# Sixteen heads of softmax: the last chunk's maxima go from a TensorE product to the bias of the exponentials

## The chip, the cores and the metric

The program runs on all eight cores of one Trainium2 chip. Every core takes one of the eight sequences of the batch through the whole network, with no exchange between cores. The metric is the device time of the slowest core in microseconds (us).

## What is computed

Four layers stand one behind the other, on a sequence of 128 tokens with 128 features and 16 heads of 8 features each. Cut to what matters:

```python
# layer 0: self attention, cross attention over 77 context tokens, gelu MLP
attn = softmax(einsum("bnhd,bmhd->bhnm", q, k) * SCALE)          # 128 x 128 per head
x = x + gate_sa * (einsum("bhnm,bmhd->bnhd", attn, v) @ sa_proj_w + sa_proj_b)
attn_c = softmax(where(context_mask, -inf, qc @ kc * SCALE))     # 128 x 77 per head
x = x + (attn_c @ vc) @ ca_proj_w + ca_proj_b
x = x + gate_ff * (gelu(ln(x) @ fc1_w + fc1_b) @ fc2_w + fc2_b)
# layer 1: attention in shifted windows of 64 tokens, top-16 cross attention, swiglu
# layer 2: rotary self attention with a mask, cross attention over 77, gelu MLP
# layer 3: prototype attention, router, three experts, sigmoid gate
```

Five of these attentions are a full softmax: SELF and CROSS in layer 0, WINDOW in layer 1, ROPE and CROSS in layer 2. The top-16 attention (TOP) and the prototype attention are written otherwise and are not touched.

## The kernel before

All state of a core stays in its on-chip memory. `PHASES` lists the stages in order: SELF, CROSS, GELU, WINDOW, TOP, GLU, ROPE, CROSS, GELUT, PROTO, EXPERTS. Every engine has its own program, written out by hand: a loop over the stages with calls in a fixed order, and a semaphore for each hand-over. Nothing is scheduled by a planner, so the order of the calls is the order of the work.

In an attention the 16 heads are four chunks of four. The scores of chunk c lie in PSUM bank c (n = 128, 77 or 64 keys per head). The steps of a softmax stage are:

- TensorE (`scores`) writes the scores; in WINDOW the products run for the first two heads of the chunks in `BY_HEAD` first, then for the other two heads, and a chunk outside `BY_HEAD` gets one product per half of the tokens for all its heads at the end (L991).
- VectorE (`maxima`) takes the negated maximum of each row and head of a chunk into `MX`, and sends `max_done`.
- ScalarE (`exps`) takes the exponentials. A chunk in `BY_HEAD` is done head by head with the maximum as bias, four instructions (L683). A chunk that isn't, waits for `sub_done` and is done in one instruction (L687).
- TensorE (`subtract`, L1039) adds the negated maxima of such a chunk to its scores in PSUM by a product of the identity with `MX`, and sends `sub_done`.
- TensorE transposes the exponentials (`transposes`: L1055 for chunks 0 to 2, L1064 for chunk 3 in two halves), VectorE and ScalarE copy them to `PT`, and TensorE multiplies by the values (`values`, L1089, in WINDOW L1081).
- GpSimd adds halves of chunks 0 and 1; VectorE sums chunks 2 and 3 (`total`, L1508) once their `exp_done` has come, then the early ones (L1518), takes reciprocals (L1534) and spreads them over `rsum_wide` (L1536). TensorE turns that (`turn_rsum`, L1097), ScalarE copies the product of the values to `OT` (`copy_o`, L716), VectorE multiplies both into `ONT` (L1545), and TensorE projects it (L1124).

Matmuls of zeros (`idle`, L794) stand at several places of TensorE's program. `BY_HEAD` has chunks 0, 1 and 2 of every kind, so chunk 3 alone goes through `subtract`. The last stage, EXPERTS, is a row of products on TensorE: for each of three experts a bias row (L1180, two records) and two products (L1183, four records).

Of the kernel before, what the change touches and what calls it, by code (L numbers as in the profile page):

```python
# [28 lines left out]
SELF, WINDOW, CROSS, TOP, ROPE, GELU, GLU, GELUT, PROTO, EXPERTS = (  # L29
    "self", "window", "cross", "top", "rope", "gelu", "glu", "gelut", "proto", "experts")  # L30
# [84 lines left out]

BY_HEAD = {SELF: (0, 1, 2), ROPE: (0, 1, 2), WINDOW: (0, 1, 2), CROSS: (0, 1, 2)}


SUMMED_BY_POOL = 2
# [17 lines left out]
def qk_chunks(p):  # L139

    return sum(n for q, n in QK_AT.values() if q == p)
# [43 lines left out]
def build(nc, first, x, ctx_t, tables, rows, key_mask0, key_mask2, self_mask, w_dram, out):  # L185
# [4 lines left out]
    with ctx:  # L190
# [6 lines left out]
        def event(name, kinds, rate=1):  # L197
            return Event(sem(name), kinds, rate)
# [106 lines left out]
        def bank(i, a, b, rows=P):  # L305
            return PS[0:rows, i, a:b]
# [60 lines left out]
        max_done = event("max_done", SOFTMAX, NCH)  # L367
        sub_done = [event(f"sub_done{c}", [kind for kind in SOFTMAX if c not in BY_HEAD[kind]]) for c in range(NCH)]
        exp_done = event("exp_done", SOFTMAX, NCH)
# [52 lines left out]
        def nk(kind):  # L422

            return NC if kind in CTX else WIN if kind == WINDOW else P
# [26 lines left out]
        def exps_of(p, c, a=0, b=None):  # L451

            kind = PHASES[p]
            b = nk(kind) if b is None else b
            if kind == WINDOW:
                return E[:, c, 0:CH // 2, :].rearrange("p i (h k) -> p (i h) k", h=2)[:, :, a:b]
            return (EC if kind in CTX else E)[:, c, :, a:b]
# [161 lines left out]
        def _(act):  # L619
# [52 lines left out]
            def exps(p, c):  # L672
                kind, n = PHASES[p], nk(PHASES[p])

                dst = exps_of(p, c)
                if c in BY_HEAD[kind]:
                    split = c == 0 and kind in SPLIT_FIRST
# [112 lines left out]
        def _(pe):  # L790
            def idle(n, at=IDLE_BANK):

                for _ in range(n):
                    pe.matmul(bank(at, 0, 512), zero_b[:, :].broadcast_to([P, P]),  # L794
                              zero_b[:, :].broadcast_to([P, 512]), start=True, stop=True)
# [190 lines left out]
            def scores_of_heads(p, c, h0, h1):  # L986

                kind, n, lo = PHASES[p], nk(PHASES[p]), 32 * c
                if kind == WINDOW:
                    for at in (0, WIN):  # L990
                        ins = pe.matmul(PS[at:at + WIN, c, h0 * n:h1 * n], QT[lo:lo + 32, at:at + WIN],  # L991
                                        KM[lo:lo + 32, h0:h1, at:at + n], start=True, stop=True, skip_group_check=True)
                    return ins
                return pe.matmul(scores_at(p, c, h0, h1), QT[lo:lo + 32, :], keys_of(p)[lo:lo + 32, h0:h1, 0:n],  # L994
                                 start=kind not in (CROSS, ROPE), stop=True)
# [7 lines left out]
            def scores(p):  # L1003
# [18 lines left out]
                for i, (h0, h1) in enumerate(halves):  # L1022
                    if kind in OWN_KV:
                        pe.wait_ge(km_ready.sem, km_ready.count(p, 2 * (i + 1) // len(halves)))
                    for c in range(first, NCH):
                        if len(halves) == 1 or c in BY_HEAD[kind]:
                            ins = scores_of_heads(p, c, h0, h1)
                            if h1 == CH:
                                ins.then_inc(s_done.sem, 1)
                if len(halves) == 2:  # L1030
                    for c in range(NCH):
                        if c not in BY_HEAD[kind]:
                            scores_of_heads(p, c, 0, CH).then_inc(s_done.sem, 1)

            def subtract(p, c):

                n = nk(PHASES[p])
                pe.wait_ge(max_done.sem, max_done.count(p, c + 1))
                pe.matmul(bank(c, 0, CH * n), ident, MX[:, c, :].unsqueeze(2).broadcast_to([P, CH, n]), start=False,  # L1039
                          stop=True, skip_group_check=True).then_inc(sub_done[c].sem, 1)  # L1040
# [58 lines left out]
            def carry_x(p):  # L1099

                if p == 0:
                    pe.wait_ge(loaded["x"], 16)
                else:
                    pe.wait_ge(x_saved.sem, x_saved.count(p))
                pe.matmul(bank(BY, 0, P), ident, X[:, :], start=True, stop=False)

            def add_bias(p):

                wait_setup(pe, bias_folded, p)
                if out_weight(p) == "co":  # L1110
                    wait_setup(pe, co_read, p)
                pe.matmul(bank(BY, 0, P), ones_f[:, :], row(out_bias(p)), start=False, stop=False)  # L1112
# [77 lines left out]
            for p, kind in enumerate(PHASES):  # L1190
                setup(p)
                idle_bank = BQ if p in QK_AT else IDLE_BANK
                if p:
                    idle(IDLE["norm"].get(p, 0), idle_bank)
                elif kind in NORMED:
                    idle(IDLE["cols"])
                if p in OPENED_EARLY:
                    carry_x(p)
                    add_bias(p)
                if kind in NORMED:  # L1200
                    transpose_xn(p)
                    if qk_chunks(p):
                        add_masks(p)
                    elif p in ROWS_AT and p > 0:
                        gate_products(p)
                    elif p != PROTO_AT:
                        idle(IDLE["modulate"].get(p, 1), idle_bank)
                if kind in HEADS:
                    if qk_chunks(p):
                        first_scores(p)  # L1210
                    project(p)
                    if p in QK_AT:
                        pe.wait_ge(qk_ready, qk_products(p))
                    idle(IDLE["scores"].get(p, 0), 3)
                    if not qk_chunks(p):
                        add_masks(p)
                    scores(p)
                    if p == 0:
                        gate_products(p)
                    if p in ROWS_AT:  # L1220
                        gate_biases(p)
                    if kind in CTX:
                        open_y(p)
                    idle(IDLE["maxima"][kind], BQ)
                    if kind == TOP:

                        steps = (top_a, left_a_ready, top_b, left_b_ready)

                        def search(half, *which):
                            for i in which:  # L1230
                                pe.wait_ge(steps[i].sem, steps[i].count(p, 2 * half))
                                idle(IDLE["search"], BSET)

                        for half in (1, 2, 3):
                            search(half, 0, 1, 2, 3)
                        search(4, 0, 1)
                        transposes(p, 0)
                        search(4, 2, 3)
                        values(p, 0)
                        search(5, 0, 1, 2, 3)  # L1240
                        search(6, 0)
                        transposes(p, 1)
                        search(6, 1, 2)
                        values(p, 1)
                        search(6, 3)
                        search(7, 0, 1, 2, 3)
                        transposes(p, 2)
                        search(8, 0, 1, 2)
                        transposes(p, 3)
                        values(p, 2)  # L1250
                    else:
                        transposes(p, 0)
                        idle(IDLE["exps"].get(kind, 0), BQ)
                        if 2 not in BY_HEAD[kind]:
                            subtract(p, 2)
                        if kind == SELF:
                            subtract(p, 3)
                        transposes(p, 1)
                        if kind != SELF:
                            subtract(p, 3)  # L1260
                        if kind != CROSS:
                            carry_x(p)
                        transposes(p, 2)
                        values(p, 0)
                        transposes(p, 3)
                        if kind != CROSS and out_bias(p) is not None:
                            add_bias(p)
                        values(p, 1)
                        values(p, 2)
                    values(p, 3)  # L1270
                    turn_rsum(p)
                    idle(IDLE["turned"])
                    project_out(p)
                if kind in MLPS:
                    mlp(p)
                if kind == PROTO:
                    proto()
                if kind == EXPERTS:
                    experts()
# [480 lines left out]
```

## Time and profile before

| | us |
|---|---|
| median of three runs | 122.57 (122.33 to 122.58) |
| the profiled execution, its own time | 122.55 |
| its span on the slowest core (core 7) | 120.8 |
| spans of the eight cores | 120.6, 120.7, 120.6, 117.9, 118.0, 117.8, 120.7, 120.8 |
| mean granted TensorE clock of the cores (share of 2.4 GHz) | 0.964, 0.962, 0.967, 0.982, 0.980, 0.982, 0.965, 0.966 |
| busy on core 7: TensorE, VectorE, ScalarE, GpSimd | 112.2, 74.7, 59.9, 31.5 |

The span runs from the first to the last instruction; 1.8 us of the execution's time lie around it. PE is TensorE's matmul pipe, PEld its weight load, DVE is VectorE, ACT is ScalarE, POOL is GpSimd. A float32 matmul leaves two records. The end of a matmul in the trace is modelled and overlaps the next one, so a group's time is a little longer than what it holds the engine for. All rows here are of core 7 unless another is named.

### The profile page before, as it was taken

How to read it: one execution, taken by the hardware profiler on the slowest of the kernel's cores; microseconds unless marked ns; L12 is line 12 of the kernel's file. 1: busy time of each engine (PE TensorE's matmuls, PEld its weight loads, DVE VectorE, ACT ScalarE, POOL GpSimd, SP SyncE). 2: the span in 40 equal slices, each digit the busy share in tenths (PEclk: the TensorE clock that was granted, in tenths of full speed). 3: DMA queues.
4: the chain of work that ended last, by engine and by line, in shares of the span. 5: the costliest groups of instructions: out<-in, count | busy, mean ns of one | idle time of the engine just before them, and what ended most of it. 6: DMA issues, size and time to landing. Idle time of an engine off the chain costs nothing.

```text
span 120.8 us, 2262 instructions; the slowest of 8 cores (117.8 to 120.8 us)
## 1 busy us (share of the span) xinstructions
PE 112.2 (93%) x806; PEld 70.8 (59%) x806; DVE 74.7 (62%) x294; ACT 59.9 (50%) x180; POOL 31.5 (26%) x57
## 2 busy tenths in 40 slices
PE   7999999989999999999998999998999999989990
PEld 2364565455674466553444794645576758879770
DVE  6436965766353784589997485569748756243322
ACT  5505950285548682045665535738604845647300
POOL 4100953030101075106873301108530201100000
PEclk9999999999999999999999999999999999999655
DMA  4796999983000000000000000000000000000000
GB/s 104 156 283 195 305 327 340 348 302 144 5 0 0 0 0 0 5 0 0 3 0 3 5 0 0 0 0 0 5 0 0 0 0 3 5 3 0 0 0 22
DMA packets 2174, 7.74 MB, mean 64 GB/s; under 512 B 753, under 2 KB 1521, under 8 KB 1777
## 3 DMA queue, kind: packets, MB, share of 16 engines
q1 hardware_dynamic: 2018, 7.53, 19.9%
q8 instruction: 6, 0.10, 0.3%
q10 hardware_dynamic: 144, 0.07, 0.2%
q14 instruction: 6, 0.05, 0.2%
HBM read 7.53 MB, written 0.07 MB: 63 GB/s over the span
## 4 chain that ended last, share of the span: by engine, by line
PE 78%; DVE 11%; ACT 6%; issue 2%; POOL 1%; DVEq 0%; POOLq 0%
PE PS L794 15%; PE PS L1055 5%; PE PS L1149 4%; PE PS L1089 4%; PE PS L994 4%; PE PS L812 3%; ACT E L683 3%; PE PS L1183 3%; PE PS L1039 3%; PE PS L1141 3%; PE PS L1133 3%; PE PS L984 2%; PE PS L1124 2%; PE PS L1064 2%; DVE MX L1452 2%; PE PS L1112 2%
## 5 line engine op out<-in xcount | busy, mean ns | idle before, releaser
L794 PE MATMUL PS<-zero_b 128*128 128x512 bf16 x99 | 30.5, 416 | 0.9 <-POOL zero_b L508 0.9
L794 PEld LDWEIGHTS PS<-zero_b 128*128 128x128 bf16 x99 | 10.5, 115 | 10.3 <-issue 5.2
L518 POOL TENSOR_TENSOR rstd<-var_eps,minus_half 128x1 f32<-128x1 f32 x10 | 5.5, 551 | 34.0 <-DVE var_eps L1303 34.0
L683 ACT ACTIVATE E<-PS,MX 128x128 f32<-128x128 f32 (+1 forms) x36 | 9.4, 367 | 4.3 <-DVE MX L1446 3.1
L628 ACT ACT_TABLE_LOAD x8 | 10.3, 1283 | 0.1
L1452 DVE TENSOR_REDUCE MX<-PS 128x4 f32<-128x308 f32 (+2 forms) x18 | 8.7, 531 | 1.8 <-PE PS L994 0.7
L633 ACT ACTIVATE X<-PS 128x128 f32<-128x128 f32 x9 | 2.5, 278 | 11.2 <-DVE stats L1299 11.2
L576 POOL TENSOR_TENSOR HS<-E 128x256 f32<-128x256 f32 (+1 forms) x6 | 3.8, 635 | 16.2 <-ACT E L683 16.2
L683 ACT ACTIVATE EC<-PS,MX 128x77 f32<-128x77 f32 x24 | 5.4, 357 | 4.9 <-DVE MX L1452 4.9
L1310 DVE TENSOR_SCALAR XN<-X,mean_var,rstd 128x128 f32<-128x128 f32 x10 | 3.5, 347 | 6.9 <-POOL rstd L518 6.9
L1503 DVE COPY PT<-PS 128x512 f32<-128x512 f32 (+2 forms) x10 | 6.3, 630 | 1.7 <-PE PS L1055 1.7
L639 ACT ACTIVATE QT<-PS,FIRST 128x128 f32<-128x128 f32 x4 | 1.5, 368 | 11.2 <-PE PS L932 6.2
L1299 DVE BATCH_NORM_STATS2 stats<-PS 128x6 f32<-128x128 f32 x9 | 2.7, 299 | 6.9 <-PE PS L1124 3.7
L1055 PE MATMUL PS<-FIRST,E 128*128 128x128 f32 x30 | 5.0, 282 | 0.8 <-ACT E L683 0.8
L1055 PE MATMUL PS<-FIRST,EC 128*77 128x128 f32 x36 | 5.4, 277 | 0.4 <-ACT EC L683 0.4
L1328 DVE TENSOR_SCALAR HT<-PS,PRM 128x128 f32<-128x128 f32 (+2 forms) x9 | 3.5, 394 | 3.6 <-PE PS L921 3.3
L1055 PEld LDWEIGHTS PS<-FIRST,EC 128*77 128x77 f32 x36 | 4.3, 147 | 2.2 <-ACT EC L683 1.5
L565 POOL TENSOR_SCALAR taken<-left_b 128x308 f32<-128x308 f32 (+1 forms) x4 | 3.5, 881 | 6.8 <-DVE left_b L1478 6.8
L700 ACT ACTIVATE E<-PS,MX 128x77 f32<-128x77 f32 x16 | 4.3, 322 | 1.8 <-DVE left_a L1466 1.8
L1055 PEld LDWEIGHTS PS<-FIRST,E 128*128 128x128 f32 x30 | 3.3, 141 | 3.2 <-ACT E L683 2.6
L1089 PE MATMUL PS<-PT,VC 77*32 77x128 f32 x96 | 4.7, 282 | 0.5 <-ACT PT L707 0.5
L707 ACT ACTIVATE PT<-PS 77x512 f32<-77x512 f32 (+2 forms) x8 | 4.5, 568 | 0.9 <-PE PS L1055 0.8
(249 smaller groups left out, 248.6 us busy)
## 6 DMA issues: line engine op xcount, KB each, us to landing
W<-in_w SPq DMA_DIRECT2D x1, 2052.5 KB, 22.1
W<-in_w SPq DMA_DIRECT2D x1, 1920.0 KB, 12.7
W<-in_w SPq DMA_DIRECT2D x1, 1600.0 KB, 18.0
W<-in_w SPq DMA_DIRECT2D x1, 832.0 KB, 6.7
W<-in_w SPq DMA_DIRECT2D x1, 256.0 KB, 4.8
W<-in_w SPq DMA_DIRECT2D x1, 192.0 KB, 4.4
W<-in_w SPq DMA_DIRECT2D x1, 128.0 KB, 2.3
TABLES<-in_tables SPq DMA_DIRECT2D x1, 128.0 KB, 12.6
```

The source lines that it names most:

```text
L518: pool.tensor_tensor(rstd[:, :], var_eps[:, :], minus_half[:, :], ALU.pow).then_inc(rstd_done.sem, 1)
L628: act.activation(table_probe[:, 3 + p:4 + p], table_probe[:, 0:1], func)
L683: ins = act.activation(dst[:, j, :], scores_at(p, c, j, j + 1), ACT.Exp, bias=MX[:, c, j:j + 1])
L700: ins = act.activation(E1[:, c, j, :], bank(c, j * NC, j * NC + NC), ACT.Exp, bias=MX[:, c, j:j + 1])
L707: act.activation(dst, src, ACT.Copy).then_inc(pt_ready[c].sem, 1)
L794: pe.matmul(bank(at, 0, 512), zero_b[:, :].broadcast_to([P, P]), zero_b[:, :].broadcast_to([P, 512]), start=True, stop=True)
L994: return pe.matmul(scores_at(p, c, h0, h1), QT[lo:lo + 32, :], keys_of(p)[lo:lo + 32, h0:h1, 0:n], start=kind not in (CROSS, ROPE), stop=True)
L1055: ins = pe.transpose(bank(c, j * P, j * P + P, n), src[:, c, j, 0:n], ident)
L1089: ins = pe.matmul(PS[32 * j:32 * j + 32, BO, 0:P], values_of(vals, c, j)[0:n, :], PT[0:n, c, j, :], start=start, stop=stop, skip_group_che ...
L1149: return pe.matmul(hidden_block(j), wt, src, start=start, stop=stop)
L1452: dve.tensor_reduce(MX[:, c, :], bank(c, 0, CH * n).rearrange("p (h k) -> p h k", h=CH), AX.X, ALU.max, negate=True).then_inc(max_done.sem, 1)
L1503: dve.tensor_copy(dst, src).then_inc(pt_ready[c].sem, 1)
```

## The change

Chunk 3 joins `BY_HEAD` for all four kinds, and the calls of `subtract` go.

```diff
-BY_HEAD = {SELF: (0, 1, 2), ROPE: (0, 1, 2), WINDOW: (0, 1, 2), CROSS: (0, 1, 2)}
+BY_HEAD = {SELF: (0, 1, 2, 3), ROPE: (0, 1, 2, 3), WINDOW: (0, 1, 2, 3), CROSS: (0, 1, 2, 3)}
...
                         transposes(p, 0)
                         idle(IDLE["exps"].get(kind, 0), BQ)
-                        if 2 not in BY_HEAD[kind]:
-                            subtract(p, 2)
-                        if kind == SELF:
-                            subtract(p, 3)
                         transposes(p, 1)
-                        if kind != SELF:
-                            subtract(p, 3)
                         if kind != CROSS:
                             carry_x(p)
                         transposes(p, 2)
```

In `exps`, chunk 3 now waits for `max_done` in place of `sub_done` and takes four instructions in place of one.

TensorE in the SELF stage, from the gate biases (L913, L916) to the transposes of chunk 2. L1055 are the transposes of the exponentials `E`, L1105 carries the residual `X` into its bank:

```order
 L913 MATMUL PS<-ROWS,ones_f 128x256
 L916 MATMUL PS<-W,FIRST 1x128
-L1055 MATMUL PS<-FIRST,E 128x128 x4
-L1039 MATMUL PS<-MX,FIRST 128x512
-L1055 MATMUL PS<-FIRST,E 128x128 x4
+L1055 MATMUL PS<-FIRST,E 128x128 x8
 L1105 MATMUL PS<-X,FIRST 128x128
 L1055 MATMUL PS<-FIRST,E 128x128 x4
```

The product between the transposes of chunk 0 and of chunk 1 is gone, and nothing else of the order moved. In the CROSS, WINDOW and ROPE stages it stood one place later, between chunk 1 and what follows.

TensorE in the WINDOW stage, where the scores (L991) are taken from the masked keys `KM` and the queries `QT`; `zero_b` is an idle matmul:

```order
 L948 MATMUL PS<-W,HT 64x64 x4
 L794 MATMUL PS<-zero_b 128x512
-L991 MATMUL PS<-KM,QT 64x128 x12
-L991 MATMUL PS<-KM,QT 64x256 x2
+L991 MATMUL PS<-KM,QT 64x128 x16
 L913 MATMUL PS<-ROWS,ones_f 128x384
```

Chunk 3's two wide score products have become four narrow ones, two of which stand ahead of the second halves of the other chunks.

ScalarE in the first CROSS stage, from the copy of the queries (L639) to the copies of the transposed exponentials (L707, L712):

```order
 L639 ACTIVATE QT<-PS,FIRST 128x128
-L683 ACTIVATE EC<-PS,MX 128x77 x12
-L687 ACTIVATE EC<-PS 128x4x77
+L683 ACTIVATE EC<-PS,MX 128x77 x16
 L707 ACTIVATE PT<-PS 77x512
 L712 ACTIVATE PT<-PS 77x256 x2
```

One exponential of four heads has become four of one head, in the same place. The other four softmax stages have the same difference at their own widths.

## Rows read from the trace of the kernel before

**Rows 1.** The page: busy time, granted clock, chain, one group (busy, mean ns | idle).

```profile
PE 112.2 (93%) x806; PEld 70.8 (59%) x806; DVE 74.7 (62%) x294; ACT 59.9 (50%) x180; POOL 31.5 (26%) x57
...
PEclk9999999999999999999999999999999999999655
...
PE 78%; DVE 11%; ACT 6%; issue 2%; POOL 1%; DVEq 0%; POOLq 0%
...
L683 ACT ACTIVATE EC<-PS,MX 128x77 f32<-128x77 f32 x24 | 5.4, 357 | 4.9 <-DVE MX L1452 4.9
```

**Rows 2.** The cores: span, mean granted clock.

```profile
core 3: 117.9 us, clock 0.982
...
core 7: 120.8 us, clock 0.966
```

**Rows 3.** Timeline, SELF: start us, us, engine, line, out<-in, count, [idle <-releaser].

```profile
11.52 2.77 ACT L683 ACTIVATE E<-PS,MX 128x128 f32<-128x128 f32 x10 [0.22 <-DVE MX L1449]
...
13.33 1.13 PE L1039 MATMUL PS<-MX,FIRST 128*128 128x512 f32 x2 [0.27 <-DVE MX L1452]
...
14.49 0.60 ACT L687 ACTIVATE E<-PS 128x512 f32<-128x512 f32 x1 [0.20 <-PE PS L1039]
...
15.84 0.66 PE L1064 MATMUL PS<-FIRST,E 128*128 128x128 f32 x4
...
16.93 0.23 DVE L1536 COPY rsum_wide<-rsum 128x128 f32<-128x128 f32 x1
...
17.63 0.33 PE L1097 MATMUL PS<-FIRST,rsum_wide 128*128 128x128 f32 x1
...
18.08 0.29 DVE L1545 TENSOR_TENSOR ONT<-PS,OT 128x128 f32<-128x128 f32 x1 [0.92 <-ACT OT L716]
```

**Rows 4.** Timeline of the ROPE stage.

```profile
81.03 2.77 ACT L683 ACTIVATE E<-PS,MX 128x128 f32<-128x128 f32 x10 [0.26 <-DVE MX L1449]
...
85.28 0.66 PE L1064 MATMUL PS<-FIRST,E 128*128 128x128 f32 x4
...
86.43 0.23 DVE L1536 COPY rsum_wide<-rsum 128x128 f32<-128x128 f32 x1
...
87.25 0.29 DVE L1545 TENSOR_TENSOR ONT<-PS,OT 128x128 f32<-128x128 f32 x1 [0.59 <-ACT OT L716]
```

**Rows 5.** Timeline of the first CROSS stage.

```profile
23.85 2.70 ACT L683 ACTIVATE EC<-PS,MX 128x77 f32<-128x77 f32 x12 [1.39 <-DVE MX L1452]
...
27.64 0.66 PE L1064 MATMUL PS<-FIRST,EC 128*77 128x128 f32 x4
...
28.80 0.23 DVE L1536 COPY rsum_wide<-rsum 128x128 f32<-128x128 f32 x1
...
29.61 0.29 DVE L1545 TENSOR_TENSOR ONT<-PS,OT 128x128 f32<-128x128 f32 x1 [0.58 <-ACT OT L716]
```

**Rows 6.** Timeline of the WINDOW stage.

```profile
40.20 0.80 PE L991 MATMUL PS<-KM,QT 32*64 32x128 f32 x28
...
41.36 2.57 ACT L683 ACTIVATE E<-PS,MX 128x64 f32<-128x64 f32 x12 [0.80 <-DVE MX L1452]
...
43.44 0.60 PE L1039 MATMUL PS<-MX,FIRST 128*128 128x256 f32 x2
...
44.80 0.44 PE L1064 MATMUL PS<-FIRST,E 128*128 128x128 f32 x2
```

**Rows 7.** Timeline of the EXPERTS stage, core 7, bias rows of the second and third expert.

```profile
114.02 0.79 PE L1180 MATMUL PS<-BEO,ones_f 1*128 1x128 f32 x2
...
115.89 0.79 PE L1180 MATMUL PS<-BEO,ones_f 1*128 1x128 f32 x2
```

**Rows 8.** The same stage on core 3, bias rows of the first and second expert.

```profile
111.15 0.48 PE L1180 MATMUL PS<-BEO,ones_f 1*128 1x128 f32 x2
...
112.21 0.48 PE L1180 MATMUL PS<-BEO,ones_f 1*128 1x128 f32 x2
```

**Rows 9.** Stretch of core 7: busy PE, PEld, DVE, ACT, POOL; granted clock; DMA.

```profile
112.50:113.00 0.50, 0.50 (x3) 0.30 (x3) 0.00 (x0) 0.27 (x2) 0.00 (x0) 0.67 0.00 0
```

## The prediction

> **What bounds the kernel now.** I read the page first: TensorE is busy for 93% of the span and holds 78% of the chain that ended last, and no other engine is over 62% [rows 1]. Work taken off TensorE can therefore pay, but only where TensorE's order is what the next step waits for. So I then read the timeline of each softmax stage, from the exponentials of chunk 3 to `ONT`. Two chains run side by side there and meet in `ONT`. One is TensorE's: transposes of chunk 3 (L1064), values, then `OT`. The other is VectorE's: sum of chunk 2, copy of a transposed chunk, sum of chunk 3, early sums, reciprocal, `rsum_wide`, and then its turn on TensorE. The second starts when chunk 2's exponentials are done, which this change does not touch, so it caps what each stage can gain. Last I read the cores and the clock near the end, since the slowest core sets the metric [rows 2, 7 to 9].
>
> **What the change removes.** Five products of the maxima go (L1039). In SELF the row shows 1.13 us for one, in WINDOW, where it is narrower, 0.60 us [rows 3, 6], but what counts is when L1064 can start. **What it adds.** ScalarE takes chunk 3 in four steps. A single one takes about 0.36 us [rows 1], and ten heads in SELF take 2.77 us, which is a step of (2.77 - 0.36)/9 = 0.27 us from one to the next, so four more heads end 1.07 us after chunk 2's. In CROSS the step is (2.70 - 0.36)/11 = 0.21 us, in WINDOW (2.57 - 0.36)/11 = 0.20 us [rows 3, 5, 6].
>
> **SELF.** Chunk 2's exponentials end at 11.52 + 2.77 = 14.29, so chunk 3's end at 15.36; in the row L687 ends at 15.09, 0.27 us sooner, after its wait for L1039 [rows 3]. But TensorE is released: the transposes of chunk 1 no longer stand behind 1.13 us of L1039, those of chunk 2 can start at 14.31, the values of chunk 0 follow by about 15.1, and L1064 then waits only for the exponentials, until 15.38 in place of 15.84. That is 0.46 us on TensorE's chain, and `OT` moves with it. VectorE's chain: `rsum_wide` ends at 16.93 + 0.23 = 17.16; with 0.05 us to start the turn, 0.33 us for it and 0.10 us to `ONT`, `ONT` can't start before 17.64, where it starts at 18.08 now [rows 3]. The smaller of the two counts: **0.44 us**.
>
> **ROPE.** The exponentials end at 83.80 + 1.07 = 84.87, L1064 can start at 84.89 in place of 85.28: 0.39 us. But `rsum_wide` ends at 86.66, and 86.66 + 0.05 + 0.33 + 0.10 = 87.14 against 87.25 now [rows 4]. VectorE's chain is next late and leaves **0.11 us**.
>
> **CROSS, twice.** Chunk 2 ends at 26.55, chunk 3 by heads at 26.55 + 0.85 = 27.40. TensorE's own order (four transposes from 26.57, of which each holds the engine for some 0.11 us of the 0.66 us that four take to their end, then chunk 0's values and the gaps around them, an estimated 0.5 us) reaches L1064 at about 27.51 in place of 27.64: 0.13 us. `rsum_wide` ends at 29.03, so `ONT` can start at 29.51 in place of 29.61 [rows 5]: **0.10 us**. The second CROSS stage repeats the pattern within 0.01 us: another **0.10 us**.
>
> **WINDOW.** Chunk 2 ends at 43.93, chunk 3 by heads at 43.93 + 0.81 = 44.74; L1064 starts at 44.76 in place of 44.80 [rows 6]: **0.04 us**. VectorE's sum of chunk 3 waits some 0.1 us longer, in a chain that has more slack than that here. Chunk 3's narrow score products now stand ahead of the second halves of the others. The trace doesn't show them in that place. The 28 records of the scores take 0.80 us, 0.03 us each [rows 6]; four more of them ahead of chunk 0's maxima cost at most 0.11 us, and if they run beside the other chunks, each of which uses its own 32 rows, nothing. I take nothing, since 0.03 us is far below half of the 0.30 us that a record of L1039 takes there at twice the width [rows 6], so the chunks already overlap; the other end takes 0.11 us off the sum.
>
> The sum is 0.44 + 0.11 + 0.10 + 0.10 + 0.04 = **0.79 us**. ScalarE's fifteen more instructions cost nothing else: its next work in each stage is the copy of chunk 2, whose place on ScalarE is hidden by TensorE's transposes and values. If that cover were gone, each stage would lose the 0.27 us that chunk 3 now ends later in SELF.
>
> **A rule beside it.** The Trainium skill, "ScalarE: Activation LUTs", section "What ACT_TABLE_LOAD costs", gives 280 ns plus 0.833 ns per element for an activation with a pointer bias, and an overlap of about 93 ns between two. At 128 elements that is an estimated step of 0.29 us where the row has 0.27. Chunk 3 would end 0.11 us later; SELF's term would be about 0.35, ROPE's stays 0.11 because VectorE bounds it, and the sum would be 0.70. The trace has the duration, so the row decides.
>
> **The end of the span.** TensorE's granted clock is 1.00 (2.4 GHz) on core 7 until it falls to 0.50 (1.2 GHz): the half microsecond from 112.5 has 0.67 [rows 9]. The engine is busy all through that half microsecond. On core 7 an expert takes 115.89 - 114.02 = 1.87 us, at 1.2 GHz; on core 3, still at 2.4 GHz, 112.21 - 111.15 = 1.06 us [rows 7, 8]. So a microsecond of this work costs 0.77 us more at the lower level, and that is most of why core 3 spans 117.9 us and core 7 120.8 us [rows 2]. If the fall on the slow cores stays at the time at which it came here, 0.79 us more of the work passes before it, which saves 0.79 x 0.77 = 0.61 us. If it moves with the work, it saves nothing: these are the two ends. I take the first, because the fall is not tied to one place of the work: core 3 is ahead of core 7 in the work and its clock falls later. The forecast is 0.79 + 0.61 = **1.40 us** of the profiled span of 120.8 and time of 122.55, 121.15 us; the median of 122.57 is 0.02 us over that run, so the predicted time is 121.2 us, with 120.8 to 121.6 for this case alone.
>
> **Rivals.** *The fall moves with the work*: only 0.79 us is gained, 121.8 us. For it speaks that the clock of cores 3 and 7 falls in the same stage. *The gain mostly doesn't arrive*: VectorE's chain shows no slack in ROPE and CROSS, and if SELF's is no better than theirs (0.1 us, because `rsum_wide` itself moves with the longer ScalarE queue) five stages give 0.4 us, 122.2 us. *Nothing measurable*, 122.5 us: the score order in WINDOW takes back 0.1, and chunk 3 by heads delays VectorE's sum in SELF and ROPE by the 0.27 us that L687 ended sooner. *Slower, by the clock in the middle*: TensorE now waits where it computed, and the WINDOW stage is the thinnest, since L1039 was 0.60 us there between waits [rows 6] and all that replaces it is waiting. If the clock falls on a core at the transposes of WINDOW, each microsecond of TensorE's path at 1.2 GHz costs 0.77 us, so from 1.40/0.77 = 1.8 us of such path on a late core the change loses. With 4.7 us, about up to the norm of the next stage, it costs 3.6 us less some 1.5 us for the waits that don't stretch: 2.1 us, and 122.57 - 1.40 + 2.1 = 123.3 us. Against it: the granted clock is in its top tenth in all slices but the last three [rows 1], and a core like core 3 has 2.9 us to spare. The Trainium skill, "TensorE: Matmul & The Clock Gate", section "What's actually happening", says that "the default state is throttled, and activity releases the throttle", which is this rival's ground. *The change doesn't do what it says* is ruled out: the order shows all five products gone.
>
> **How the numbers follow.** Chances: the forecast 0.50, the fall moving with the work 0.20, most of it not arriving 0.10, nothing measurable 0.07, slower by the clock 0.13. About 0.2% (0.25 us) is what a measurement of this kernel can tell from no change. Faster by more than that is the first three, 0.80; within it 0.07; slower 0.13. The range of 8 in 10 starts at 120.8, the forecast's own lower end (SELF and ROPE each better by 0.1 us, times 1.77), and reaches to 122.4, which takes in the first three and leaves out the slower case and about half of the unmeasurable one.
>
> **What would show it.** Right: L1064 starts at about 15.4 in SELF, and `ONT` follows `rsum_wide`'s turn there; in CROSS and ROPE `ONT` is released by the turn and no longer by `OT`, with gains of about 0.1 us; WINDOW hardly changes; the products of PROTO start 0.8 us sooner after the start of the projections in SELF; and more of EXPERTS runs at 1.00. Wrong: a granted clock below 1.00 anywhere between 8 and 105 us on the slowest core; `rsum_wide` later than 5.6 us after chunk 0's second half starts in SELF (17.16 - 11.52); or the fall of the clock at the same product of EXPERTS as before on all cores.

## The result and the profile after

| | before | after |
|---|---|---|
| median of four runs, us | 122.56 (122.33 to 122.58) | 121.45 (121.28 to 121.52) |
| ratio to before | 1 | 0.9912 (0.9895 to 0.9929) |
| profiled execution, us | 122.55 | 121.52 |
| its span on the slowest core, us | 120.8 (core 7) | 119.7 (core 2) |

The changed kernel is 1.1 us faster; 121.2 us was forecast, in a range of 120.8 to 122.4. In the changed kernel every line of the code behind the removed calls has a number that is 6 lower (`ONT` is L1539, `rsum_wide` L1530, the shared bias product still L1112).

The page of the kernel after, core 2, against [rows 1]: busy times, granted clock in 40 slices, chain, the exponentials of CROSS.

```profile
PE 109.1 (91%) x791; PEld 68.7 (57%) x800; DVE 75.0 (63%) x294; ACT 61.5 (51%) x195; POOL 31.5 (26%) x57
...
PEclk9999999999999965699999999999999999999997
...
PE 69%; DVE 14%; ACT 11%; issue 2%; POOL 1%; DVEq 0%; POOLq 0%
...
L683 ACT ACTIVATE EC<-PS,MX 128x77 f32<-128x77 f32 x32 | 7.1, 375 | 4.9 <-DVE MX L1446 4.9
```

TensorE is 3.1 us less busy and its share of the chain falls from 78% to 69%; ScalarE and VectorE take over, since TensorE now waits for the exponentials. But the clock has moved too: the low slices are no longer the last three but three in the middle. This core is not like the others. The cores of the kernel after, span and mean granted clock:

```profile
core 0: 117.8 us, clock 0.993
core 1: 119.4 us, clock 0.968
core 2: 119.7 us, clock 0.964
core 3: 119.5 us, clock 0.968
...
core 7: 119.6 us, clock 0.965
```

There are now three kinds of core, and the windows of the granted clock tell them apart. Core 1 falls late, as the slow cores did before [rows 9]; the granted clock stands behind the five busy times. Core 1 of the kernel after:

```profile
111.00:111.50 0.50, 0.50 (x4) 0.38 (x3) 0.16 (x1) 0.50 (x3) 0.00 (x0) 1.00 0.00 0
111.50:112.00 0.50, 0.50 (x4) 0.38 (x4) 0.00 (x0) 0.10 (x1) 0.00 (x0) 0.73 0.00 0
```

Core 2 of the kernel after, in WINDOW, at the norm behind it, and through EXPERTS:

```profile
42.00:42.50 0.50, 0.50 (x4) 0.35 (x4) 0.50 (x2) 0.50 (x5) 0.36 (x1) 1.00 0.00 0
42.50:43.00 0.50, 0.34 (x3) 0.20 (x2) 0.43 (x2) 0.50 (x4) 0.31 (x1) 0.87 0.00 0
49.00:49.50 0.50, 0.50 (x4) 0.26 (x3) 0.28 (x2) 0.22 (x1) 0.11 (x1) 0.50 0.00 0
49.50:50.00 0.50, 0.50 (x5) 0.19 (x2) 0.00 (x0) 0.00 (x0) 0.44 (x1) 0.80 0.00 0
110.00:116.00 6.00, 5.96 (x42) 4.91 (x40) 2.42 (x13) 3.02 (x11) 0.00 (x0) 1.00 0.00 0
```

A mean of 0.87 in the half microsecond from 42.5 means 1.00 for 0.37 us of it and 0.50 for the rest. So its clock falls to 1.2 GHz at 42.5 + 0.37 = 42.87 us, stays there for 6.8 us, and does not fall in EXPERTS at all. Cores 2, 5 and 7 do this, cores 1, 3, 4 and 6 fall late, and core 0 falls only behind its last expert's products.

Where the time went, stage by stage: from the start of `ONT` in one softmax stage to the start of `ONT` in the next, in us. The first column starts at SELF's first projection (L934), the last ends at PROTO's first score product (L1154).

| | to SELF | CROSS | WINDOW | TOP | ROPE | CROSS | PROTO | sum |
|---|---|---|---|---|---|---|---|---|
| before, core 7 | 9.76 | 11.54 | 17.30 | 19.59 | 20.74 | 10.78 | 9.00 | 98.72 |
| after, core 1 | 9.33 | 11.45 | 17.30 | 19.59 | 20.64 | 10.70 | 9.00 | 98.01 |
| after, core 2 | 9.32 | 11.44 | 18.98 | 20.47 | 20.65 | 10.70 | 9.00 | 100.56 |

Core 1 gains 0.71 us of work. Core 2 gains the same in SELF, CROSS and ROPE and loses 1.68 us in WINDOW and 0.88 us behind it.

SELF in the kernel after, core 1, timeline in the form of [rows 3]:

```profile
11.06 3.81 ACT L683 ACTIVATE E<-PS,MX 128x128 f32<-128x128 f32 x14 [0.22 <-DVE MX L1443]
...
14.92 0.66 PE L1064 MATMUL PS<-FIRST,E 128*128 128x128 f32 x4
...
16.46 0.23 DVE L1530 COPY rsum_wide<-rsum 128x128 f32<-128x128 f32 x1
...
16.74 0.33 PE L1097 MATMUL PS<-FIRST,rsum_wide 128*128 128x128 f32 x1
...
16.85 0.28 ACT L716 ACTIVATE OT<-PS 128x128 f32<-128x128 f32 x1 [0.80 <-PE PS L1089]
...
17.18 0.29 DVE L1539 TENSOR_TENSOR ONT<-PS,OT 128x128 f32<-128x128 f32 x1 [0.49 <-ACT OT L716]
```

Counted from the start of the exponentials, L1064 starts at 3.86 us where it was 4.32, and `ONT` at 6.12 where it was 6.56 [rows 3]. `rsum_wide` starts at 5.40 and was 5.41: VectorE's chain has not moved. The turn ends at 17.07, `OT` at 17.13 and `ONT` starts at 17.18, so both chains now end within 0.06 us of each other, with `OT` the last.

### The profile page after: what moved, and what is told of

It reads as the page before. It is cut to its first block, busy times and chain, and to the rows that moved or that the text cites. A ratio compares the mean times of both kernels' runs of the same rounds, so it can differ in the third digit from the quotient of the medians.

```text
span 119.7 us, 2256 instructions; the slowest of 8 cores (117.8 to 119.7 us)
## 1 busy us (share of the span) xinstructions
PE 109.1 (91%) x791; PEld 68.7 (57%) x800; DVE 75.0 (63%) x294; ACT 61.5 (51%) x195; POOL 31.5 (26%) x57
## 3 DMA queue, kind: packets, MB, share of 16 engines
q1 hardware_dynamic: 2018, 7.53, 20.6%
HBM read 7.53 MB, written 0.07 MB: 63 GB/s over the span
## 4 chain that ended last, share of the span: by engine, by line
PE 69%; DVE 14%; ACT 11%; issue 2%; POOL 1%; DVEq 0%; POOLq 0%
PE PS L794 14%; ACT EC L683 5%; ACT E L683 4%; PE PS L1149 4%; PE PS L994 4%; PE PS L1089 3%; PE PS L812 3%; PE PS L1141 3%; PE PS L1133 3%; DVE MX L1446 3%; PE PS L1055 3%; PE PS L1124 2%; PE PS L1112 2%; PE PS L1064 2%; PE PS L1081 2%
## 5 line engine op out<-in xcount | busy, mean ns | idle before, releaser
L794 PE MATMUL PS<-zero_b 128*128 128x512 bf16 x90 | 28.0, 413 | 1.6 <-POOL zero_b L508 0.9
L683 ACT ACTIVATE E<-PS,MX 128x128 f32<-128x128 f32 (+1 forms) x48 | 12.3, 381 | 4.3 <-DVE MX L1440 3.1
L683 ACT ACTIVATE EC<-PS,MX 128x77 f32<-128x77 f32 x32 | 7.1, 375 | 4.9 <-DVE MX L1446 4.9
L639 ACT ACTIVATE QT<-PS,FIRST 128x128 f32<-128x128 f32 x4 | 1.5, 368 | 11.0 <-PE PS L932 6.8
L1055 PE MATMUL PS<-FIRST,E 128*128 128x128 f32 x30 | 5.4, 295 | 1.7 <-ACT E L683 1.7
L1055 PE MATMUL PS<-FIRST,EC 128*77 128x128 f32 x36 | 5.6, 281 | 0.8 <-ACT EC L683 0.8
L1055 PEld LDWEIGHTS PS<-FIRST,EC 128*77 128x77 f32 x36 | 4.1, 147 | 2.7 <-ACT EC L683 2.0
L1055 PEld LDWEIGHTS PS<-FIRST,E 128*128 128x128 f32 x30 | 3.1, 141 | 4.3 <-ACT E L683 4.3
L707 ACT ACTIVATE PT<-PS 77x512 f32<-77x512 f32 (+2 forms) x8 | 4.8, 595 | 0.3 <-PE PS L1055 0.3
```

The costliest lines, as they stand in the source:

```text
L683: ins = act.activation(dst[:, j, :], scores_at(p, c, j, j + 1), ACT.Exp, bias=MX[:, c, j:j + 1])
L707: act.activation(dst, src, ACT.Copy).then_inc(pt_ready[c].sem, 1)
L1055: ins = pe.transpose(bank(c, j * P, j * P + P, n), src[:, c, j, 0:n], ident)
```

## The experiments

Each stands beside runs of the kernel before on the same chip, with a median of 122.5 us in every case. Of these 37 executions one took 120.59 us, with no core over 118.8 us, and one 125.84 us. The experiments ask four things: whether the parts add up, what a late fall of the clock adds, what makes the clock fall in the middle, and which chain caps each stage.

### SELF alone

```diff
-BY_HEAD = {SELF: (0, 1, 2), ...}
+BY_HEAD = {SELF: (0, 1, 2, 3), ...}      # the other three kinds as before
```

> Only SELF takes its fourth chunk by heads; ROPE, WINDOW and both CROSS stages keep the product L1039. My theory: ONT of SELF comes 0.44 us sooner, no other stage changes, and the clock falls in EXPERTS at about the time it fell before (111.6 to 113.6 us), so that 0.44 us more of the work is at 2.4 GHz: 0.44 x 1.77 = 0.78 us, a time of 121.8 us. Rival (the fall moves with the work): 0.44 us alone, 122.1 us. No fall of the clock in the middle by either.

Measured: 121.73 us (121.55 to 121.80), ratio 0.9934 (0.9921 to 0.9948), 0.80 us less than before. SELF is 9.32 us long, 0.44 to 0.45 less than before, and all other stages are as before. So a gain of 0.44 us of work was worth 0.80 us of time, and 0.44 x 1.77 = 0.78. That is what a late fall gives that keeps its time while the work moves; the rival's 122.1 us lies outside the runs.

### All but WINDOW

```diff
-BY_HEAD = {..., WINDOW: (0, 1, 2, 3), ...}
+BY_HEAD = {..., WINDOW: (0, 1, 2), ...}      # the other three kinds as in the changed kernel
```

> SELF, ROPE and both CROSS stages by heads, WINDOW keeps its product L1039. My theory: the fall of the clock near 43 us that three cores of the changed kernel show comes from WINDOW's missing product, so no core falls there; the products of PROTO start 0.7 us sooner after SELF's projections than before (98.0 us in place of 98.7), the slowest core ends at about 119.4 us and the time is 121.2 us. Rival (the fall near 43 us comes from the earlier stages moving the work, not from WINDOW's own change): at least one core falls there again, QK is 2.5 us late on it, and the time is 121.4 us or more.

Measured: 121.20 us (121.14 to 121.24), ratio 0.9894 (0.9880 to 0.9907), and no core of the profiled execution falls in the middle. Work up to PROTO is 97.97 us, as short as with WINDOW's part: that part brings no shorter path.

### WINDOW alone

```diff
-BY_HEAD = {..., WINDOW: (0, 1, 2), ...}
+BY_HEAD = {..., WINDOW: (0, 1, 2, 3), ...}      # the other three kinds as before
```

> Only WINDOW takes its fourth chunk by heads. My theory: ONT of WINDOW within 0.03 us of before, nothing gained on the path, and on some cores the clock falls at 43 to 44 us and comes back some 7 us later, 2.5 us lost there; the time is 122.3 to 123.2 us. Rival (the fall needs the earlier stages' change too): the clock is at 2.4 GHz in the middle on all cores and the time is 122.6 us.

Measured: 122.54 us (122.41 to 122.68), no change. But cores 3 and 7 fall in the middle. The cores of this kernel:

```profile
core 0: 118.0 us, clock 0.985
core 1: 120.7 us, clock 0.967
core 2: 117.8 us, clock 0.984
core 3: 120.9 us, clock 0.965
```

The windows of its core 3 in WINDOW, with the granted clock behind the busy times:

```profile
43.50:44.00 0.50, 0.34 (x4) 0.20 (x2) 0.43 (x3) 0.50 (x5) 0.22 (x1) 1.00 0.00 0
44.00:44.50 0.50, 0.50 (x6) 0.26 (x6) 0.50 (x2) 0.50 (x4) 0.50 (x1) 0.52 0.00 0
```

The fall in the middle thus comes from WINDOW's own change and needs none of the others. It costs core 3 about 2.5 us (101.2 us of work in place of 98.7), and still core 3 ends within 0.2 us of core 1, which falls late instead. That is why the time of the whole kernel hardly shows it.

### The two halves of WINDOW's change

The first has chunk 3's scores wide again and its exponentials by head; the second keeps the product of the maxima in WINDOW and has only the narrow scores. The second computes something else: its output is not the reference's, and why is not shown. Its instructions and their widths are the ones wanted.

```diff
# wide_scores
-                        if len(halves) == 1 or c in BY_HEAD[kind]:
+                        if len(halves) == 1 or c < 3:
-                        if c not in BY_HEAD[kind]:
+                        if c == 3:
# narrow_scores: all but WINDOW, and
-                        if len(halves) == 1 or c in BY_HEAD[kind]:
+                        if len(halves) == 1 or c in BY_HEAD[kind] or kind == WINDOW:
-                        if c not in BY_HEAD[kind]:
+                        if c not in BY_HEAD[kind] and kind != WINDOW:
```

> The changed kernel, but chunk 3's scores in WINDOW are again two wide products behind all the others, while its exponentials stay head by head. My theory: the fall of the clock in WINDOW comes from the waits that stand where the product of the maxima was, so some cores still fall there and lose about 2.5 us, and the time stays at 121.4 us; the wide scores give WINDOW back its 0.04 us (17.27 us in place of 17.31 from ONT to ONT). Rival: the new order of the score products starves the array; then no core falls in the middle and the time is 121.2 us, as it is without WINDOW's change.

> The other half of WINDOW's change alone: the changed kernel, but in WINDOW chunk 3 keeps the product of the maxima and its one exponential, and only its scores are taken in the new narrow order. My theory: no core's clock falls in the middle, 121.2 us, and WINDOW is 0.00 to 0.05 us longer than with the old order (17.30 to 17.35 us). Rival (the order of the scores matters for the clock): falls in the middle and 121.4 us.

Measured: wide scores 121.34 us (121.23 to 121.53), narrow scores 121.38 us (121.14 to 121.39). The times don't separate the two, the traces do. With wide scores and no product of the maxima core 1 falls in WINDOW; with narrow scores and the product kept no core does. Core 1 with wide scores, windows:

```profile
42.50:43.00 0.50, 0.41 (x2) 0.28 (x2) 0.43 (x2) 0.50 (x5) 0.43 (x1) 0.63 0.00 0
```

Core 2 with narrow scores, the same view:

```profile
42.50:43.00 0.50, 0.50 (x6) 0.43 (x4) 0.44 (x2) 0.35 (x2) 0.30 (x1) 1.00 0.00 0
43.00:43.50 0.50, 0.50 (x10) 0.32 (x8) 0.50 (x3) 0.44 (x2) 0.50 (x1) 1.00 0.00 0
```

So the order of the scores isn't needed for the fall. One core against none would be thin, as the cores of one execution differ. But the traces also show which cores fall: it goes with when a core starts. In us from its first instruction to its first projection in SELF (L934):

| kernel | cores that fall in WINDOW | the other cores |
|---|---|---|
| changed | 7.53, 7.56, 7.62 | 7.09, 7.38, 7.85, 7.98, 8.30 |
| wide scores | 7.45 | 7.29, then 7.89 to 8.34 |
| changed, 128 rows (below) | 7.66 | 6.96 to 7.30, then 7.70 to 7.96 |
| VectorE's sum left out (below) | 7.43, 7.47 | 6.82 to 7.25, then 8.29, 8.34 |
| narrow scores | none | 6.89, 7.16, 7.56, 7.58, 7.59, 7.73, 7.86, 8.00 |
| two idle products, 128 rows (below) | none | 7.05, 7.15, 7.62, 7.66, then 7.86 to 8.22 |
| two idle products (below) | none | 7.05 to 7.29, then 7.86 to 8.16 |
| all but WINDOW | none | 6.69 to 7.40, then 7.75 to 8.11 |

Without the product of the maxima all seven cores that start between 7.43 and 7.66 us fall, and no other. With the product kept, three cores that start in that stretch don't fall, though the scores are narrow. So it is the missing product that lets the clock fall, and only on a core that reaches WINDOW at a certain time. (In WINDOW alone, where SELF and CROSS are 0.53 us longer, the two that fall start at 7.90 and 8.12.) The traces of the last two kernels have no core in that stretch and can't tell.

WINDOW is 17.29 to 17.33 us long in both on the undisturbed cores: the expected 0.04 us from the wide scores didn't come. Why, the timeline says. In the kernel before, core 7, GpSimd's product of the bias rows with the gates (L531) and TensorE's load for the projection's bias rows (L1112):

```profile
43.97 0.99 POOL L531 TENSOR_TENSOR ROWS<-ROWS,GATES 1x384 f32<-1x384 f32 x1 [0.33 <-DVE ROWS L1368]
...
45.16 0.29 PEld L1112 LDWEIGHTS PS<-ROWS,ones_f 1*128 1x128 f32 x2 [0.17 <-POOL ROWS L531]
```

In the kernel after, core 3, with the scores and the transposes of chunk 3:

```profile
39.34 0.69 PE L991 MATMUL PS<-KM,QT 32*64 32x128 f32 x32
...
43.10 0.99 POOL L531 TENSOR_TENSOR ROWS<-ROWS,GATES 1x384 f32<-1x384 f32 x1 [0.33 <-DVE ROWS L1362]
...
43.94 0.44 PE L1064 MATMUL PS<-FIRST,E 128*128 128x128 f32 x2
...
44.31 0.29 PEld L1112 LDWEIGHTS PS<-ROWS,ones_f 1*128 1x128 f32 x2 [0.17 <-POOL ROWS L531]
```

L1064 starts 4.60 us after the scores in both kernels ([rows 6] for before), so it has gained nothing itself. And in both L1112 waits for GpSimd, 4.96 and 4.97 us after the scores began, and the values of chunks 1 to 3 stand behind it. Nothing that L1064 could gain can pass that wait.

### Two idle products in WINDOW

```diff
-        "exps": {WINDOW: 1, ROPE: 1}
+        "exps": {WINDOW: 2, ROPE: 1}
...
                         transposes(p, 1)
+                        if kind == WINDOW:
+                            idle(1, BQ)
```

> The changed kernel with two matmuls of zeros more in WINDOW, one ahead of the transposes of chunk 1 and one behind them, where the engine waits for exponentials. My theory: the clock stays at 2.4 GHz near 43 us on all cores, ONT of WINDOW moves by under 0.05 us, the slowest core is then set by the fall in EXPERTS, 119.4 us or a little less, and the time is 121.2 us, 0.25 us under the changed kernel. Rival 1 (the matmuls of zeros delay the transposes, 0.2 us each): 0.2 to 0.4 us more in WINDOW, 121.5 us. Rival 2 (matmuls of zeros don't hold the clock): falls near 43 us as in the changed kernel, 121.45 us.

Measured: 121.24 us (121.16 to 121.30), ratio 0.9898 (0.9883 to 0.9913). No core of the profiled execution falls in the middle, but none of them starts between 7.43 and 7.66 us either. WINDOW is still 17.29 to 17.31 us long, so the two products fit into the waits. The gain of 0.2 us over the changed kernel agrees with leaving WINDOW out, but the ratios' intervals overlap; the clear case comes below, with 128 rows.

### Products over 128 rows

In PROTO and EXPERTS eight products (16 records) have operands of 77 rows. This one sets the three buffers to zero at the start and lets the products run over all 128; the values don't change. First the kernel before with it, then the kernel with the two idle products, then the changed kernel without them, and a control that only sets the buffers to zero.

```diff
+            pool.memset(PWT[:, :], 0.0).then_inc(consts_ready, 1)
+            pool.memset(VWR[:, :], 0.0).then_inc(consts_ready, 1)
+            pool.memset(VWH[:, :, :], 0.0).then_inc(consts_ready, 1)
...
-                wt = VWH[0:NC, j, :] if part == 1 else ...
-                src = (HT[:, :], PWT[0:NC, :], ...)[part]
+                wt = VWH[:, j, :] if part == 1 else ...
+                src = (HT[:, :], PWT[:, :], ...)[part]
```

> The kernel before, with the products of the prototype values in PROTO and EXPERTS (L1149's second half, L1167) over all 128 rows of the array in place of 77: the 51 further rows of weights and of the moving operand are zeroed once at the start by GpSimd, so the results and the number of columns stay. My theory: the late fall of the clock depends on how much of the array the products of this stage use, so the clock falls later or not at all before the last product; the slowest core ends about 3 us sooner, like the cores whose fall came late, span 117.8 us in place of 120.8, time 119.7 us. Rival (only the time that the engine is busy counts, which stays the same): the fall stays at 111.6 to 113.6 us and the time at 122.5 us.

> The changed kernel with both: the two matmuls of zeros in WINDOW, and the products of PROTO and EXPERTS over 128 rows. My theory: neither fall of the clock is left, the products of PROTO start 98.0 us after SELF's projections and the slowest core ends 0.7 us before that of the last kernel, span about 117.2 us, time 119.0 us. Rival: the fall in EXPERTS stays, the slowest core ends at 119.3 us and the time is 121.2 us.

> The changed kernel with the products of PROTO and EXPERTS over 128 rows, and without the two idle matmuls in WINDOW. If the fall in WINDOW is independent of what happens in PROTO, a core that falls there loses 2.5 us with no late fall to escape: 117.4 + 2.5 = 119.9 us of span, a time of 121.7 us, slower than the changed kernel. Rival (the fall in WINDOW needs something that the wide products or the zeroing at the start also change): 119.5 us, as with the idle matmuls.

> The kernel before with only the three buffers set to zero by GpSimd at the start, and the products still over 77 rows: a control for the gain of the products over 128 rows. My theory (what holds the clock is the number of rows that the products use): late falls as in the kernel before and 122.5 us. Rival (the zeroing at the start shifts the work or the clock): 120.0 us, as with 128 rows.

| kernel | us | ratio to before |
|---|---|---|
| before, 128 rows | 120.02 (119.92 to 120.31) | 0.9799 (0.9783 to 0.9815) |
| changed, two idle products, 128 rows | 119.48 (119.31 to 119.58) | 0.9749 (0.9735 to 0.9764) |
| changed, 128 rows | 121.37 (119.42 to 121.49) | 0.982 (0.9646 to 0.9993) |
| before, buffers set to zero alone | 122.42 (119.87 to 122.64) | |

In the kernel before, the late falls are of two kinds: five cores fall at 111.6 to 112.7 us and span 120.6 us or more, three at 113.1 to 113.6 and span 118. With 128 rows the first kind is gone, with the work unchanged (98.7 us up to PROTO); four cores still fall at 113.4 to 114.5. The cores span 117.0 to 118.1 us in place of 117.8 to 120.8. The windows of its core 0, at the time where core 1 of the kernel before fell:

```profile
111.50:112.00 0.50, 0.50 (x4) 0.38 (x4) 0.26 (x2) 0.50 (x4) 0.00 (x0) 1.00 0.00 0
112.00:112.50 0.50, 0.50 (x4) 0.38 (x5) 0.00 (x0) 0.23 (x2) 0.00 (x0) 1.00 0.00 0
```

The control seems weak at first: three of its four runs are at 122.4 to 122.6 us, but the profiled one is at 119.87 with no such fall either. The start times say why. With products over 77 rows and the work of the kernel before, all seven cores that start at 7.77 us or later fall at 111.6 to 112.7 us (five in the kernel before, two with WINDOW alone), and no core that starts by 7.58 us falls before 113.1. In the control's trace no core starts later than 7.58. With 128 rows three cores start at 7.76 to 7.93, and none of them falls before 118.3. The kernels with 0.7 us or more less work say the same: with 77 rows and no fall in WINDOW every core that starts at 7.05 to 8.00 us falls by 112.1, with 128 rows none before 115.1. With the control's other three runs at the old time, it is thus the rows and not the zeroing that moves the fall.

The third line is the price of the fall in WINDOW with nothing left to hide it. Its ratio has a wide interval because its runs lie in two groups. Five of six runs are at 121.2 to 121.5 us and one at 119.42, and the two idle products bring five of five to 119.3 to 119.6, with two cores of the trace starting at 7.62 and 7.66 us and not falling. The cores of the third kernel:

```profile
core 3: 117.6 us, clock 1.000
core 4: 116.8 us, clock 1.000
core 5: 119.6 us, clock 0.965
core 6: 117.4 us, clock 0.991
```

One core out of eight falls (0.56 in the half microsecond from 43.0), spans 2.0 us more than the next and sets the metric. I had expected 121.7 us. The kernel of the second line is the fastest of all.

### VectorE's sum of chunk 3 left out

```diff
+                if c == 3 and PHASES[p] in (ROPE, CROSS):
+                    dve.tensor_scalar(totals[:, c, :], MX[:, c, :], 0.0, 64.0, ALU.mult, ALU.add).then_inc(dve_total.sem, 1)
+                    return
```

> The changed kernel with VectorE's sum of chunk 3 in ROPE and both CROSS stages left out: a constant stands in its place (four elements), so the output is not the reference's. It asks whether VectorE's chain caps these stages, as the prediction has it. My theory: with 0.5 us (ROPE) and 0.3 us (CROSS) off that chain, TensorE's chain is the later one and ONT comes 0.39 us sooner in ROPE than in the kernel before (0.10 in the changed kernel) and 0.13 us sooner in CROSS (0.09 in the changed kernel). Rival (TensorE's chain is the later one already): no change against the changed kernel, 0.10 and 0.09 us.

The sums of chunk 3 in ROPE and CROSS are left out, with a constant in their place. It ran once, at 121.01 us. Measured by stage, the undisturbed cores: ROPE 20.40 us where the changed kernel has 20.64, the two CROSS 11.43 and 10.68 where it has 11.45 and 10.70. ROPE gains 0.34 us over the kernel before, nearly the 0.39 us of TensorE's chain: there VectorE's chain is the cap. In CROSS nothing more comes. The timeline of the first CROSS on core 2 of this kernel has `rsum_wide` done at 27.20 and its turn on TensorE only at 27.55, behind the values of chunks 1 to 3:

```profile
26.62 1.01 PE L1089 MATMUL PS<-PT,VC 77*32 77x128 f32 x24
...
26.97 0.23 DVE L1533 COPY rsum_wide<-rsum 128x128 f32<-128x128 f32 x1
27.55 0.33 PE L1097 MATMUL PS<-FIRST,rsum_wide 128*128 128x128 f32 x1
27.67 0.28 ACT L716 ACTIVATE OT<-PS 128x128 f32<-128x128 f32 x1 [0.51 <-PE PS L1089]
```

## Why the prediction held, and where it did not

**SELF.** Right to 0.01 us: 0.44 us forecast, 0.44 to 0.45 measured. TensorE's chain gained the 0.46 us worked out, and `ONT` comes 0.49 us after the end of `rsum_wide`, where 0.48 was forecast.

**ROPE.** 0.11 us forecast, 0.10 measured, and VectorE's chain is what caps it. The row has the releaser that was forecast, the turn; core 1 of the kernel after:

```profile
85.45 0.23 DVE L1530 COPY rsum_wide<-rsum 128x128 f32<-128x128 f32 x1
...
86.17 0.29 DVE L1539 TENSOR_TENSOR ONT<-PS,OT 128x128 f32<-128x128 f32 x1 [0.49 <-PE PS L1097]
```

**CROSS.** 0.10 us each forecast, 0.08 or 0.09 each measured. The size is right, the cap isn't: I took VectorE's chain (0.10) over TensorE's (0.13). With VectorE's shortened nothing more came, and `ONT` is still released by `OT`, not by the turn. So TensorE's chain is the cap. Core 1 of the kernel after, whose exponentials start at 22.95:

```profile
25.71 0.66 PE L1055 MATMUL PS<-FIRST,EC 128*77 128x128 f32 x4 [0.20 <-ACT EC L683]
...
26.66 0.66 PE L1064 MATMUL PS<-FIRST,EC 128*77 128x128 f32 x4
```

The transposes of chunk 2 start 2.76 us behind the exponentials, where the sum took 2.72. That 0.04 us is the miss: the four transposes and the estimated 0.5 us behind them were to take 0.94 us together and took 0.95.

**WINDOW.** 0.04 us forecast, nothing measured (17.30 us in both rows of the table). Two steps of that term failed. L1064 was to start 0.02 us behind the exponentials and starts about 0.06 behind them, at the same 4.60 us after the scores as before. And it doesn't set the end there: L1112 stands behind it and waits for GpSimd's `ROWS` in both kernels. The score order costs nothing, as taken. The sum is thus 0.71 us in place of 0.79.

**The rule on ScalarE.** The step between two exponentials of 128 elements is (3.81 - 0.36)/13 = 0.27 us in the kernel after, as in [rows 3]. The Trainium skill, "ScalarE: Activation LUTs", section "What ACT_TABLE_LOAD costs", gave an estimated 0.29; the measurement decides. The prediction worked that figure through at 128 elements alone. At 77 and 64 elements that section of the Trainium skill gives estimated steps of 0.25 and 0.24 us. The rows have 0.21 and 0.20. By the estimated steps each CROSS term would be about 0.07 us and WINDOW's a loss of about 0.12, and their sum about 0.5 us, not 0.70. That 0.70 lies so close to the measured 0.71 is chance: the term that it lowered, SELF's, came in full.

**The end of the span.** The fall stayed in time, on the cores that fall late. Core 1 is the clean pair, as it starts its first projection at 7.77 and at 7.85 us. Before, L1154 starts at 106.49 and the clock falls at 111.58; after, at 105.86 and 111.73. So 0.78 us more of the work passes at 2.4 GHz, and the span goes from 120.7 to 119.4 us: 1.3 us, and 0.71 x 1.77 = 1.26. SELF alone (0.80 us for 0.44) and all but WINDOW (1.33 us for 0.72) say the same. It holds for the cores that start at 7.7 to 8.05 us, which end within 0.2 us of the slowest core that falls late, or are it; at an equal start they fall at an equal time (7.77 and 111.58 before, 7.79 and 111.61 in all but WINDOW). It doesn't hold for every core. One that starts at 7.09 us falls at 113.57 before and at 110.16 after (core 3 and core 4), and spans 117.9 and 119.1 us: it got slower. Which starting times meet an early fall has moved with the work, a case that neither the forecast nor its rival had.

**The step that failed.** I gave the fall in the middle 0.13, as a case apart that ends slower, and took 0 from it in the forecast. It came, in the place named: at the transposes of WINDOW, on three cores of eight. Its price was well sized, 2.5 us against 2.1. What was wrong is the account of what it then does. I added it to a core that also falls late, and got 123.3 us. But in these traces a core that falls in WINDOW runs EXPERTS at 1.00, so it pays 2.5 us in place of the late fall's price. The three cores, which start at 7.53 to 7.62, end at 119.5 to 119.7 us; with narrow scores and the product kept, cores that start at 7.56 to 7.59 fall late and end at 119.2 to 119.3. The net price on such a core is about 0.4 us, and not 2.1. The sign listed as wrong, a clock under 1.00 between 8 and 105 us on the slowest core, was there. Without it the time is 121.2 us, which all but WINDOW gave: the forecast of 121.2 was right for a kernel that the change is not. That the measured 121.45 lies so near to it is in this respect luck: one loss took the place of another of about its size.

The Trainium skill, "TensorE: Matmul & The Clock Gate", section "What's actually happening", has the state without activity as the throttled one. The fall in WINDOW agrees with it in direction: TensorE is busy for 0.34 of the half microsecond in which core 2 falls, and for all of it with narrow scores and the product kept. TensorE in the kernel after, core 2, ahead of the fall at 42.87:

```profile
41.06 0.44 PE L1055 MATMUL PS<-FIRST,E 128*128 128x128 f32 x2 [0.30 <-ACT E L683]
41.34 0.38 PE L794 MATMUL PS<-zero_b 128*128 128x512 bf16 x1
41.88 0.44 PE L1055 MATMUL PS<-FIRST,E 128*128 128x128 f32 x2 [0.17 <-ACT E L683]
42.16 0.39 PE L1105 MATMUL PS<-X,FIRST 128*128 128x128 f32 x2
42.70 0.58 PE L1055 MATMUL PS<-FIRST,E 128*128 128x128 f32 x2 [0.16 <-ACT E L683]
```

In the kernel before, core 7, the pair of chunk 1 has its wait too, and that of chunk 2 has none:

```profile
43.16 0.44 PE L1055 MATMUL PS<-FIRST,E 128*128 128x128 f32 x2 [0.17 <-ACT E L683]
...
44.10 0.38 PE L1055 MATMUL PS<-FIRST,E 128*128 128x128 f32 x2
```

So what replaced the product of the maxima is one wait of 0.16 us and a first one that grew from 0.20 to 0.30. The late fall doesn't agree with that section: TensorE is busy for the whole of the slice in which core 1 falls.

## What to carry to other kernels

When a product is taken off the bounding engine, ask per stage which wait is next (here VectorE's sums in ROPE, TensorE's own order in CROSS, and a bias row from GpSimd in WINDOW), and ask also what the removed work did for the clock: here the clock fell on three cores of eight, with waits of 0.1 to 0.2 us in its place. Read the clock and span of every core and not of the slowest alone, and compare cores that start at the same time: two different losses of about the same size can hide behind one maximum, and removing one of them then shows nothing. Where cores fall in a stretch of products over part of the rows, try operands padded with zeros to all 128 rows, since such a product (L1149) took a median of 275 ns over 77 rows and over 128.

## What the runs showed of the hardware that was not expected

- Products over 128 rows in place of 77 keep the clock up in the stretch behind them: 122.54 to 120.02 us for the kernel before, with no less work. The control with the buffers alone at zero has three runs of four at the old time, and cores that start at the same time fall with 77 rows and not with 128. What the chip measures stays open.
- Whether and when a core falls goes with when it starts: at an equal start between 7.7 and 8.05 us it falls at an equal time, though the work is 0.7 us further on, and in WINDOW only cores that start between 7.43 and 7.66 us fall (7.90 and 8.12 with WINDOW alone). Why is not shown.
- After a fall in WINDOW the clock is at 0.50 for 6.8 us (42.87 to 49.70 on core 2), though TensorE is busy for nearly all of it (1.00 of the microsecond from 43 and 2.00 of the two from 44).
- In no trace did a core that fell in WINDOW fall again before the last expert's products were done. Why is not shown.
